# Attention followed by RWKV on eight cores: another order of VectorE's work beside the products

### Which function is being tuned?

```python
mu, var = input.mean((1, 2)), input.var((1, 2))
xn = (input - mu) * rsqrt(var + EPS) * gamma + beta       # input: (4, 64, 256), per sample
q  = Wq @ xn + bq                                         # 8 heads of 64 channels
k, v = split(Wkv @ context + bkv)
att = softmax(q^T k * c ** -0.5)                          # per head 256 x 256
x   = input + Wo @ (att v) + bo
# then, first step of the next layer:
xa  = (x - mean(x)) * rsqrt(var(x) + EPS) * ln1_w + ln1_b # over 256 channels
```

### What was edited?

Two parts of the residual of samples 0 and 1, the moments and the normalising step move from the end of a slot to just behind `take_pT`. In slots 5, 6 and 12 the product's copy stays ahead of the row maximum, in slots 1, 3, 7, 8 and 13 the row maximum now comes first. The product `z` of sample 3 moves from slot 10 to slot 12, on all engines.

```diff
-    IN_SLOT = {1: ("z", 1), 3: ("qq", 4), 5: ("qq", 5), 6: ("qq", 6), 7: ("qq", 7), 8: ("z", 2), 10: ("z", 3),
+    IN_SLOT = {1: ("z", 1), 3: ("qq", 4), 5: ("qq", 5), 6: ("qq", 6), 7: ("qq", 7), 8: ("z", 2), 12: ("z", 3),
                13: ("ln", 0)}
+
+    RESIDUALS = {5: (0, 0), 6: (0, 1), 9: (1, 0), 10: (1, 1)}
+    TAKEN_FIRST = (5, 6, 12)
...
             if g > 0:
                 take_pT(g - 1)
-            if g in IN_SLOT:
+            if g in RESIDUALS:
+                add_residual(*RESIDUALS[g])
+            if g == UNITS // 2 + 3:
+
+                dve.wait_ge(residual_added, 2)
+                norm1.moments(nc, dve, X, 0)
+            if g == UNITS // 2 + 4:
+                norm1.normalise(nc, dve, X, 0)
+            if g in IN_SLOT and g in TAKEN_FIRST:
                 take(*IN_SLOT[g])
             if g + 2 < UNITS:
                 row_max(g + 2)
+            if g in IN_SLOT and g not in TAKEN_FIRST:
+                take(*IN_SLOT[g])
             if g + 1 < UNITS:
                 if g == UNITS - 2:
                     low_inputs(nc, dve, shared, 0)
                 for h in range(2) if g > 0 else (1,):
                     invert_sums(g + 1, h)
-            if 0 < m < B - 1 and v in (1, 2):
-                add_residual(m - 1, v - 1)
             if g == UNITS - 1:
                 for part in range(2):
                     add_residual(B - 2, part)
-            if m == B - 2 and v == 3:
-
-                dve.wait_ge(residual_added, 2)
-                norm1.moments(nc, dve, X, 0)
-            if m == B - 1 and v == 0:
-                norm1.normalise(nc, dve, X, 0)
```

### What does the profiler show before the change?

The page is one execution under the profiler, slowest core; times in us unless marked ns, Lnnn a source line. Parts: engine busy times, 40 slices in busy tenths (PEclk is TensorE's granted clock), DMA queues, the critical chain, the costliest instruction groups (busy, mean ns, idle before and its releaser), DMA issues.

```text
span 118.9 us, 2669 instructions; the slowest of 8 cores (118.3 to 118.9 us)
## 1 busy us (share of the span) xinstructions
PE 106.3 (89%) x936; PEld 70.8 (59%) x940; DVE 88.0 (74%) x213; ACT 69.8 (59%) x216; POOL 48.0 (40%) x103
## 2 busy tenths in 40 slices
PE   5998879999999899997997997989988999889990
PEld 2256646576765556555555753856857798644980
DVE  0345849687877668869769759899799999678852
ACT  4033579688988788867899856333443206524830
POOL 0000155084846653938676700004797795000000
PEclk9999999999999999999999999999999999999999
DMA  3965999700000000000000000000000000000002
GB/s 47 288 152 139 356 288 335 241 0 8 0 8 0 0 0 0 8 0 0 6 3 0 0 6 0 0 0 0 0 0 8 0 0 0 0 0 0 0 6 88
DMA packets 1981, 5.91 MB, mean 50 GB/s; under 512 B 432, under 2 KB 1584, under 8 KB 1840
## 3 DMA queue, kind: packets, MB, share of 16 engines
q1 hardware_dynamic: 1680, 5.40, 15.3%
q10 hardware_dynamic: 288, 0.33, 0.8%
HBM read 5.47 MB, written 0.26 MB: 48 GB/s over the span
## 4 chain that ended last, share of the span: by engine, by line
PE 57%; DVE 21%; ACT 8%; issue 7%; DMA 3%; POOL 2%; DVEq 0%; ACTq 0%
PE psum L690 10%; PE psum L730 8%; PE psum L143 6%; PE psum L710 5%; ACT probs L566 5%; DVE neg_max L453 4%; PE psum L670 3%; DMA X<-x_dram 3%; PE psum L1371 3%; PE psum L660 3%; DVE s L1049 3%; PE psum L1261 2%; DVE xj L971 2%; DVE a L1038 2%; PE psum L1442 2%
## 5 line engine op out<-in xcount | busy, mean ns | idle before, releaser
L387 POOL TENSOR_SCALAR probs<-probs,recip 128x256 f32<-128x256 f32 x64 | 29.6, 481 | 26.1 <-DVE recip L459 26.1
L566 ACT ACTIVATE probs<-psum,neg_max 128x256 f32<-128x256 f32 x64 | 29.7, 476 | 2.4 <-DVE neg_max L453 2.3
L453 DVE TENSOR_REDUCE neg_max<-psum 128x4 f32<-128x1024 f32 x16 | 19.5, 1219 | 2.2 <-PE psum L690 2.2
L730 PE MATMUL psum<-pT,z 128*64 128x256 f32 x128 | 17.2, 391 | 1.7 <-DVE pT L483 1.5
L690 PE MATMUL psum<-cd,qq 64*128 64x256 f32 x128 | 18.0, 397 | 0.4 <-ACT qq L575 0.2
L143 PE MATMUL psum<-idle 128*128 128x512 bf16 x42 | 12.7, 439 | 2.8 <-ACT probs L566 1.2
L730 PEld LDWEIGHTS psum<-pT,z 128*64 128x64 f32 x128 | 8.0, 136 | 9.9 <-issue 5.4
L945 POOL TENSOR_TENSOR rs<-r,s 128x256 f32<-128x256 f32 x15 | 11.5, 773 | 4.7 <-ACT r L1172 2.2
L566 ACT ACTIVATION_READ_ACCUMULATOR probs<-psum,neg_max 128x1 f32 x64 | 13.3, 207 | 0.0
L690 PEld LDWEIGHTS psum<-cd,qq 64*128 64x128 f32 x128 | 11.9, 186 | 2.1 <-issue 0.7
L710 PEld LDWEIGHTS psum<-ident,probs 64*128 64x128 f32 x256 | 9.4, 138 | 6.0 <-issue 5.8
(11 more groups left out here) (146 smaller groups left out, 167.9 us busy)
## 6 DMA issues: line engine op xcount, KB each, us to landing
params_sb<-params_dram SPq DMA_DIRECT2D x1, 3888.0 KB, 14.9
cd<-ctx_dram SPq DMA_DIRECT2D x2, 256.0 KB, 5.9
params_sb<-params_dram SPq DMA_DIRECT2D x1, 322.5 KB, 6.6
params_sb<-params_dram ACTq DMA_DIRECT2D x1, 260.0 KB, 4.4
X<-x_dram SPq DMA_DIRECT2D x1, 256.0 KB, 4.0
out_dram<-X SPq DMA_DIRECT2D x2, 128.0 KB, 1.9
params_sb<-params_dram ACTq DMA_DIRECT2D x1, 65.0 KB, 3.7
state_sb<-state_dram SPq DMA_DIRECT2D x1, 32.0 KB, 1.7
```

The costliest lines, as they stand in the source:

```text
L387: nc.gpsimd.tensor_scalar(row, row, recip[:, s, n:n + 1], 1.0, ALU.mult, ALU.mult)\
L453: nc.vector.tensor_reduce(neg_max[:, g % 2, :], both_scores(g), mybir.AxisListType.X, ALU.max, negate=True)\
L566: nc.scalar.activation(probs[:, g % PROBS, h, q, :], scores(g, h)[:, q * C:(q + 1) * C], ACT.Exp, bias=neg_max[:, s, n:n + 1], accum_out=s ...
L730: ins = nc.tensor.matmul(acc[m % 2][HALF[h]], z[:, m, k, 2 * v + h, :], pT[:, g % 2, h, k, :], start=v == 0 and k == 0, stop=v == HP - 1 a ...
```

### How long did it take before?

| what | before |
|---|---|
| time, median of 3 runs | 120.59 us (120.59 to 123.49) |
| the profiled execution's own time | 120.72 us |
| its span on the slowest core (all cores 118.3 to 118.9) | 118.9 us |
| TensorE busy | 106.3 us (89%) |
| VectorE busy | 88.0 us (74%) |
| ScalarE busy | 69.8 us (59%) |
| GpSimd busy | 48.0 us (40%) |

### What was predicted before the run?

TensorE was taken to bound the kernel where the change acts, so only its gaps counted: 120.6 - 1.9 (gaps) + 0.2 (new waits) = 118.9 us. The forecast was 119.0 us, range 118.1 to 120.3.

### Did it help?

The kernel now needs 1.1% less time.

The changed kernel took 119.33 us (median of 4 runs, 119.18 to 119.56) against 120.61 us for the kernel before: a ratio of 0.989, 95% interval 0.9876 to 0.9904, so 1.3 us faster. The profiled execution took 119.56 us, its span on the slowest core is 117.8 us. Some executions of a kernel are several per cent slower, on one or a few cores (of the kernel before up to 129.87 us); every ratio and interval here compares the others. The work is the same, 2669 instructions; what moved is when TensorE runs.

The account below looks back on a forecast made before the run.

Parts of the forecast that it names:

- The main cause: VectorE: a residual (0.46 or 0.43 us) directly ahead of the copy to pT delays it, and TensorE's next product or attended sum waits.
- The gaps of 0.23 and 0.20 us: TensorE gaps hanging on ScalarE's late statistics and exponentials; claimed to vanish together with the 0.62 us gap.
- behind the attention: After the attention: nothing changes there and it starts when the last units end, so the saving should carry through.
- The gaps, mis-sized: TensorE from 35 to 62 us: six idle gaps, together 1.88 us, counted as the saving.
- The copies behind the maxima: Product copies behind row maxima: end 1.70 us (z: 1.91) after VectorE is free, against TensorE's 0.70 + 1.08 (z: 1.13 + 1.08).
- 0.2 us had been charged: New waits in the unit of the turned input and the unit of the moved z: 0.2 us for both.
- The way to end slower: Copies behind maxima late by their whole length in five units: 2.75 us against 1.88 us saved, giving 121.5 us.

### Why was the prediction right, and which of its terms were not?

The prediction was 119.0 us in a range of 118.1 to 120.3, no change by over 2%; the kernel took 119.33 us against 120.6. The main cause is the one it named: VectorE ran work with slack (in four units a residual, in one the moments, in one the normalising step) directly ahead of its copy to `pT`, for which TensorE's next product or attended sum waits, while it had idle time elsewhere in the unit. Placing the residuals, the moments and the normalising step alone, with `z` and the row maxima where they were, took the kernel to 118.38 us, where the kernel before took 120.72 us beside it: 2.3 us faster. No run placed the residuals without the moments and the normalising step; in slots 5 to 7, where only residuals were placed, TensorE took 0.95 us less. The gaps of 0.23 and 0.20 us, behind the moments and the normalising step, were ended by ScalarE, as the prediction had it, and went with this placing too. The whole change is only 1.3 us faster because its other visible part, the row maxima ahead of the products' copies, gives about 1.15 us of that back: with the maxima alone put back behind the copies the changed kernel took 118.18 us, and with the maxima alone put ahead the kernel before rose to 121.54 us. Moving the product `z` of sample 3 from slot 10 to slot 12 and nothing else gave 120.41 us, 0.3 us less than before.

In slot g TensorE runs the scores of unit g + 2, in some slots a product, the attended sum of unit g - 1 and the turn of unit g, which transposes its probabilities. The stretches of TensorE, cut at the starts of its turns in the traces (from the start of the scores of unit 3 to that of the attended sum of unit 14, on the slowest core of each), show where each piece lies, in us:

| stretch | before | whole change | changed kernel, maxima put back | placing alone | maxima ahead alone | `z` moved alone |
|---|---|---|---|---|---|---|
| slot 1, to the turn | 2.98 | 3.25 | 3.02 | 2.98 | 3.25 | 3.01 |
| slots 2 to 4 | 8.69 | 8.97 | 8.69 | 8.70 | 8.96 | 8.69 |
| slots 5 to 7 | 10.53 | 10.08 | 9.59 | 9.58 | 10.58 | 10.53 |
| slots 8, 9 | 6.49 | 6.49 | 6.49 | 6.50 | 6.49 | 6.50 |
| slots 10 to 12 | 10.42 | 9.10 | 9.12 | 9.19 | 10.57 | 10.11 |
| slot 13 | 3.36 | 3.68 | 3.15 | 3.17 | 3.87 | 3.37 |
| slots 14, 15 | 5.41 | 5.09 | 5.42 | 5.41 | 5.09 | 5.41 |
| sum | 47.88 | 46.66 | 45.48 | 45.53 | 48.81 | 47.62 |
| device time | 120.61, later 120.72 | 119.33 | 118.18 | 118.38 | 121.54 | 120.41 |

The sums differ by -1.22, -2.40, -2.35, +0.93 and -0.26 us from before, the device times, each against the kernel before that was measured beside it, by -1.28, -2.54, -2.34, +0.82 and -0.31: nothing of note is gained or lost behind the attention, as predicted.

Point by point:

- The gaps, mis-sized. The prediction summed the recorded idle times of TensorE, 0.16 + 0.37 + 0.30 + 0.62 + 0.23 + 0.20 = 1.88 us. Placing alone gave back 2.35 us over the same stretches. A recorded gap is smaller than the delay, since without a gap the records overlap: with placing alone the product of slot 6 starts 0.20 us before the scores' record ends (35.56 + 1.14 = 36.70 against 36.50), where before it started 0.16 us after it. That unit, from the turn of slot 5 to that of slot 6, became 0.37 us shorter (3.56 to 3.19), not 0.16. The Trainium skill, Perfetto Trace Analysis, Tensor Engine Instruction (MATMUL, LD_WEIGHTS), says that the end time of a matmul in the profile is estimated and not observed; that fits these rows, though no run here tests it.
- The copies behind the maxima, the step that failed. The prediction counted that a maximum and the copy of a product behind it take 1.22 + 0.48 = 1.70 us from VectorE's being free, while TensorE spends 0.70 + 1.08 = 1.78 us on the product and the attended sum before it needs the bank: "just hidden". The trace of the whole change shows three things that it left out. VectorE's being free does not start the maximum: in slot 3 it waits 0.44 us more, for the scores, so that both sums run from the end of the scores. TensorE's records overlap, so that from there to the attended sum's end pass 1.43 us (27.94 to 29.37) and not 1.78. And the turn starts 0.25 us after the copy's end. The bank can be used 1.90 us after the scores (29.84), not 1.70, and is wanted after 1.43: a gap of 0.47 us. With `z`, whose copy is longer, the bank can be used 2.1 us after the scores; in slot 8 TensorE was busy for 2.09 us of them, which hides the wait, in slot 1 for 1.88. In slots 1, 3, 7 and 13 the wait shows as 0.24, 0.47, 0.40 and 0.45 us, 1.56 us in sum, where 0.2 us had been charged for slot 13 and the moved `z` together. The moved `z` itself shows no cost: no gap stands in slots 12 and 13 ahead of the attended sums.
- A return that was not foreseen. With the maximum of slot 13 ahead of the copy of `ln`, the last two slots are 0.32 us shorter (5.41 to 5.09), in the whole change and with the maxima alone. The sums of unit 14 are then inverted sooner, and GpSimd starts its four multiplications 0.1 us ahead of the turn of slot 13 rather than 0.8 us after its start. So they end (61.71 + 1.85 = 63.56 us) before VectorE's two operations that form the inputs of the next layer (63.82), which then take 0.60 instead of 0.96 us beside GpSimd's multiplications, and the sums of unit 15, inverted behind them, are there sooner. This is read from the rows; no run isolated it.
- The way to end slower that the prediction named, the copies of all five units in which the maximum goes ahead exposed by their whole length (2.75 us), came about in part: four of them, 1.56 us.
- The two errors had opposite signs: 0.5 us too little for the gaps removed, and about 1 us too little for the new waits (1.15 against 0.2 us). They partly cancelled, and that the forecast came within 0.4 us is luck in this sense. The range does not owe its hit to it: with the measured 2.35 us for the gaps alone the sum gives 120.6 - 2.35 + 0.2 = 118.45 us, with the measured 1.15 us for the waits alone 120.6 - 1.88 + 1.15 = 119.87 us, both inside 118.1 to 120.3.

What remains open: whether moving `z` has any use once the rest is placed (118.18 us with it, 118.38 us without, intervals that overlap).

### What carries over to other kernels?

On an engine that serves the bottleneck in program order, ask of every instruction what stands directly ahead of the copy that the bottleneck waits for: work with slack (a residual, statistics) belongs behind that copy, in the wait that follows, and this alone was worth 2.3 us here. Filling a wait with a long instruction (a maximum of 1.22 us into a wait of 0.84 to 1.3 us) ahead of another copy that the bottleneck needs only moves the gap: count its start from the input it needs, not from when the engine is free, take the bottleneck's time from starts in a trace without gaps and not from the lengths of its records, and add the time from the copy's end to the waiting matmul. Test the parts of a reordering one at a time; a net gain can hide a part that loses.

### What did the runs show of the hardware?

- From the end of VectorE's copy of a product to the start of the turn that waits for it pass 0.25 to 0.26 us in the whole change (29.59 to 29.84 in slot 3; 41.80 + 0.47 = 42.27 to 42.53 in slot 7). From the end of its copy to `pT` to the product or attended sum that waits, in the kernel before, it was 0.10 to 0.14 us (36.59 to 36.69 in slot 6; 54.30 + 0.69 = 54.99 to 55.13 in slot 11). Why the turn takes longer is not shown.
- VectorE's two operations that form the inputs of the next layer (`xx`) took 0.60 us together where GpSimd was idle, and 0.96 us where GpSimd multiplied the probabilities of unit 14 in the same moment; GpSimd's four multiplications then took 2.02 rather than 1.85 us. The same two operations for the other samples, about 9 us later beside an idle GpSimd, took 0.61 us in the whole change and with the maxima put back alike. VectorE's timeline with the maxima put back behind the copies:

```profile
61.79 0.96 DVE L230 SCALAR_TENSOR_TENSOR xx<-sx_time,params_sb,xa_time 128x128 f32<-128x128 f32 x2
```

GpSimd's timeline of the same kernel:

```profile
60.60 2.02 POOL L390 TENSOR_SCALAR probs<-probs,recip 128x256 f32<-128x256 f32 x4 [0.61 <-DVE recip L462]
```

VectorE's timeline of the whole change:

```profile
63.82 0.60 DVE L230 SCALAR_TENSOR_TENSOR xx<-sx_time,params_sb,xa_time 128x128 f32<-128x128 f32 x2
```

and GpSimd's of it:

```profile
61.71 1.85 POOL L390 TENSOR_SCALAR probs<-probs,recip 128x256 f32<-128x256 f32 x4 [0.23 <-DVE recip L462]
```

The Trainium skill, SBUF — State Buffer, Who interferes with whom, says that a VectorE instruction with two inputs in SBUF contends with a GpSimd instruction that reads SBUF. The rows agree in that both grew when they met, by 0.36 and 0.17 us; no run here took the two apart with everything else equal.
